# Differential attention on one core: the shift of four units of a head, divided by columns between VectorE and GpSimd

### Which function is being tuned?

```python
energy = jnp.einsum('bqhad,bkhad->bahqk', qd, kd)       # a: two maps per head
causal = jnp.triu(jnp.ones((s, s), dtype=bool), 1)
energy = jnp.where(causal, NEG, energy)
scores = jax.nn.softmax(energy / np.sqrt(D), axis=-1)
diff = scores[:, 0] - lam * scores[:, 1]
diff = jnp.where(causal, NEG, diff)
diff = jax.nn.softmax(diff, axis=-1)
att = jnp.einsum('bhqv,bvhd->bqhd', diff, v)
```

### What does the change do?

In the units of tiles 7, 6, 5 and 4, the last 3, 3, 2 and 1 blocks of 128 columns are shifted and scaled by GpSimd. VectorE keeps the first 5, 4, 4 and 4 blocks. GpSimd's part stands in its queue behind the scaling of the following unit and waits for the maximum of the difference. TensorE waits for it before the second chunk of a unit. The units of tiles 0 to 3 stay as they are.

```diff
+POOL_BLOCKS = {7: 3, 6: 3, 5: 2, 4: 1}
...
+        s_dif2 = sem("later_columns_shifted")
...
+                def shift_rest(h, u):
+
+                    b, t = u % UB, TILES[u]
+                    rest = ex[b][0][:, (t + 1 - POOL_BLOCKS[t]) * P:(t + 1) * P]
+                    pool.wait_ge(s_dmax, 8 * h + u + 1)
+                    pool.tensor_scalar(rest, rest, dmax[:, b:b + 1], zrec[:, b, 0:1], ALU.subtract, ALU.mult).then_inc(s_dif2, 1)
+
                 def head(h, hh, last):
                     for u in range(8):
                         scale(h, u)
+                        if u % 2 == 1:
+                            shift_rest(h, u - 1)
...
                         pe.wait_ge(s_pt, Q0CH + NCH * h + i0 + c + 1)
+                        if c == 1:
+                            pe.wait_ge(s_dif2, 4 * h + u // 2 + 1)
...
-                    b, n = u % UB, (TILES[u] + 1) * P
+                    b, n = u % UB, (TILES[u] + 1 - POOL_BLOCKS.get(TILES[u], 0)) * P
                     e0 = ex[b][0][:, 0:n]
                     dve.wait_ge(s_dmax, 8 * h + u + 1)
                     dve.tensor_scalar(e0, e0, dmax[:, b:b + 1], zrec[:, b, 0:1], ALU.subtract, ALU.mult).then_inc(s_dif, 1)
```

### What did one profiled run look like?

One profiled execution on the slowest core, in us unless ns is written; L12 is line 12 of the kernel. 1 busy time (PEld: TensorE's weight loads), 2 busy tenths in 40 slices (PEclk: granted clock), 3 DMA queues, 4 the chain that ended last, 5 costly groups with the idle time before them and its releaser, 6 DMA issues.

```text
span 795.6 us, 14603 instructions
## 1 busy us (share of the span) xinstructions
PE 702.0 (88%) x4876; PEld 588.5 (74%) x4876; DVE 600.9 (76%) x1515; ACT 486.5 (61%) x1132; POOL 400.5 (50%) x618
## 2 busy tenths in 40 slices
PE   4889999957769999999999999999995888999996
PEld 4689999954456677666767766676774758999996
DVE  5846675635969999999999999999996775666751
ACT  2235565521477888787887878888885134556551
POOL 1543224325536667676666766666761045432342
PEclk9989999986959999999999999999999769999999
DMA  9967648950000000000000000000000024875411
GB/s 206 349 196 220 196 139 248 253 143 9 0 1 2 1 1 1 2 1 1 1 1 2 2 1 2 1 1 1 2 1 1 27 73 153 241 207 165 142 18 14
DMA packets 47088, 60.17 MB, mean 76 GB/s; under 512 B 6351, under 2 KB 41377, under 8 KB 47008
## 3 DMA queue, kind: packets, MB, share of 16 engines
q1 hardware_dynamic: 38576, 51.01, 20.6%
q0 software_dynamic: 8448, 8.35, 5.8%
HBM read 44.67 MB, written 17.90 MB: 79 GB/s over the span
## 4 chain that ended last, share of the span: by engine, by line
PE 57%; DVE 14%; ACT 13%; issue 10%; POOL 3%; DMA 3%; POOLq 0%; SPq 0%; DVEq 0%; ACTq 0%
PE ps L997 9%; ACT exps_ L714 8%; PE ps L958 7%; DVE nmax L1255 6%; PE ps L875 5%; PE ps L876 5%; PE ps L877 5%; PE ps L972 5%; PE ps L859 4%; PE ps L858 4%; PE ps L857 4%; POOL dispatched L500 3%; DVE exps_ L1275 2%; ACT weightsT L728 2%; PE ps L810 1%
## 5 line engine op out<-in xcount | busy, mean ns | idle before, releaser
L714 ACT ACTIVATE exps_<-ps,nmax 128x1024 f32<-128x1024 f32 (+7 forms) x256 | 191.0, 746 | 46.9 <-DVE nmax L1255 46.7
L1255 DVE TENSOR_REDUCE nmax<-ps 128x1 f32<-128x1024 f32 (+7 forms) x256 | 190.7, 745 | 32.3 <-PE ps L959 32.3
L573 POOL TENSOR_SCALAR exps_<-exps_,zlam,zrec 128x1024 f32<-128x1024 f32 (+7 forms) x128 | 121.2, 947 | 114.9 <-DVE zrec L1261 113.2
L958 PE MATMUL ps<-kst,qst 128*128 128x512 f32 (+3 forms) x384 | 131.3, 407 | 24.1 <-ACT exps_ L714 23.2
L997 PE MATMUL ps<-weightsT,vst 128*32 128x128 f32 x1152 | 149.2, 275 | 0.3 <-ACT weightsT L728 0.3
L997 PEld LDWEIGHTS ps<-weightsT,vst 128*32 128x32 f32 x1152 | 115.2, 109 | 20.2 <-issue 11.0
L1179 DVE SCALAR_TENSOR_TENSOR hlo<-ps,hhi 128x320 fp32r<-128x320 f32 x128 | 62.8, 492 | 76.3 <-ACT hhi L640 76.2
L875 PE MATMUL ps<-w2hi,hhi 128*128 128x256 f32 x384 | 109.2, 284 | 0.9 <-ACT ysb L648 0.9
L876 PE MATMUL ps<-w2lo,hhi 128*128 128x256 f32 x384 | 107.7, 281 | 0.0
L877 PE MATMUL ps<-w2hi,hlo 128*128 128x256 f32 x384 | 107.7, 280 | 0.0
L972 PE MATMUL ps<-const,exps_ 128*128 128x128 f32 x576 | 98.1, 280 | 6.7 <-DVE exps_ L1275 6.7
(11 more groups left out here) (145 smaller groups left out, 1347.5 us busy)
## 6 DMA issues: line engine op xcount, KB each, us to landing
w1raw<-in_L_ffn_w SPq DMA_DIRECT2D x16, 1024.0 KB, 5.3
w2raw<-in_L_ffn_w SPq DMA_DIRECT2D x16, 1024.0 KB, 9.0
dispatched<-zeros SPq DMA_DIRECT2D x2, 2580.0 KB, 19.6
dsp<-dispatched SPq DMA_DIRECT2D x14, 258.0 KB, 5.1
dsp<-dispatched SPq DMA_DIRECT2D x14, 129.0 KB, 5.2
x<-in_L_attn_x SPq DMA_DIRECT2D x2, 512.0 KB, 5.2
x<-residual SPq DMA_DIRECT2D x8, 128.0 KB, 2.4
out<-x SPq DMA_DIRECT2D x2, 512.0 KB, 3.9
```

The costliest lines, as they stand in the source:

```text
L573: pool.tensor_scalar(e1, e1, zlam[:, b:b + 1], zrec[:, b, 1:2], ALU.mult, ALU.mult).then_inc(s_scaled, 1)
L714: act.activation(ex[u % UB][s][:, 0:n], score_region(u, s)[:, 0:n], ACT.Exp, bias=nmax[:, u % UB, s:s + 1], scale=1.0, accum_out=zsum[:, u ...
L958: pe.matmul(o[:, a:b], q, keys, start=True, stop=(b < n))
L1255: dve.tensor_reduce(nmax[:, u % UB, s:s + 1], score_region(u, s)[:, 0:n], AX_X, ALU.max, negate=True).then_inc(s_nm, 1)
```

### How long did it take before?

| | |
|---|---|
| median of 3 runs | 800.96 us (798.21 to 802.17) |
| profiled execution | 797.4 us, span 795.6 us |
| PE busy | 702.0 us, 88% of the span |
| DVE (VectorE) busy | 600.9 us, 76% |
| ACT (ScalarE) busy | 486.5 us, 61% |
| POOL (GpSimd) busy | 400.5 us, 50% |
| L1275, the shift, 128 times | 75.9 us, mean 593 ns |
| L573, the scaling on GpSimd, 128 times | 121.2 us, mean 947 ns |

### What was predicted before the run?

VectorE, busy most of every head but also waiting for TensorE's scores, was not taken to set the pace alone. Losing 0.2 us a head at the largest unit's shift, 3 to 4 us in 16 heads, gave 804 us, range 797 to 813.

### Faster or slower?

New time over old: 1.0123, so slower.

The changed kernel takes 810.15 us (median of 4 runs, 809.54 to 810.33), the kernel before 800.21 us (4 runs). The ratio is 1.0123 with a 95% interval of 1.0096 to 1.015: slower by 10 us, about 0.6 us for each of the 16 heads. The profiled span went from 795.6 to 807.7 us.

A forecast was written before the change was run, and what follows sets the result against it.

The forecast's parts named there:

- the 3 to 4 us of the sum: Forecast loss over 16 heads: at the largest unit's shift, 0.17 us saved turns into 0.2 us lost a head.
- VectorE's shorter shifts stand mostly in front of waits: Shifts ending earlier only lengthen VectorE's waits for TensorE's scores; of perhaps 0.6 us gained a head, 0.17 lies on the path.
- the shift of the largest unit loses 0.2 us a head: VectorE's part would be held about 0.4 us until GpSimd's is done, turning 0.17 us saved into 0.2 lost.
- the collisions at the other units are mostly absorbed: The other three shifts collide with GpSimd too, mostly before absorbing waits; later copies and masks behind them got no price.
- GpSimd's four parts cost 2.3 us a head: Four more GpSimd operations a head, 0.67 us for 384 columns, less for smaller ones; its idle time would cover them.

### Why the forecast of a loss held, and where its reasons failed

**The main cause.** GpSimd's part of the last divided unit, 128 columns and 1.09 us, stands in GpSimd's queue ahead of the mask and the scaling of the next head's first unit. In the timeline of one passage the scaling of 1024 columns (1.20 us) therefore starts 1.08 us after the reciprocal's start instead of 0.34, and is in full course when VectorE begins the subtraction of 512 columns. That subtraction reads two maps in SBUF and does not get through beside it: it ends 0.53 us after the scaling, and takes 1.56 us instead of 0.79. These 0.77 us arrive in full at the next head: a head of the two profiled executions took 24.14 us instead of 23.32, and up to the subtraction only 0.05 of the difference had arisen. It was so in 13 of the 15 passages between heads, and 13 times 0.77 us are 10.0 us. In the two others the subtraction went first, took 0.69 and 0.68 us, and held the scaling (1.71 and 1.73 us); the head with the latter took 23.22 us. Four runs show the cause too. With this one unit left whole the kernel took 800.88 us (ratio 1.0002); with this one alone divided, 812.27 us; with nothing divided but an unrelated GpSimd operation of 1.17 us at this place, 811.2 us; and with everything divided but the scaling held until the subtraction was done, 803.22 us, against 799.65 us of the kernel before. What makes these last 3.6 us was not tried by itself.

The Trainium skill, in "SBUF — State Buffer", section "SBUF: two separate sides", says that when a VectorE instruction with two SBUF inputs meets a GpSimd instruction that reads SBUF, whichever starts first holds the shared pair of ports for its whole length while the other is fully blocked. By that rule the subtraction would do its columns only after the scaling, and the traces agree: its end lies 0.53 to 0.54 us behind the scaling's in one passage each of six kernels. The passage with the scaling of 1.73 us would be the same rule with the other one first.

**The time and its direction.** 804 us were forecast, with a range of 797 to 813, and slower than before; 810.15 us were measured. The loss was three times the 3 to 4 us of the sum, because the sum priced another place. The direction was right for a reason that measured next to nothing, and that the time fell into the range was luck.

**That VectorE's shorter shifts stand mostly in front of waits.** This held. The shifts of 896 and 768 columns went from 0.75 and 0.67 us to 0.54 as 512 columns (the mean of all shifts of that width), and with the three largest units divided the time did not move.

**That the shift of the largest unit loses 0.2 us a head.** This step failed by its size. The shift of 640 columns was held beside GpSimd's part and took 0.84 us, 0.04 us more than the 1024 columns before. The saving was eaten, as expected, but little more: with the three largest units divided the time was 0.02% longer, with an interval of -0.09 to 0.13%.

**That the collisions at the other units are mostly absorbed.** This is the step that failed in kind. The forecast said that the masks and copies behind GpSimd's parts would come later, and gave this no price, since VectorE waits 0.91 us behind the shift of 640 columns. That wait was still there in the changed kernel, 0.87 to 0.90 us in most heads, so the shift was absorbed. It did not help GpSimd, whose queue was needed right behind it for an operation that blocks the next subtraction. The price of this place was 0.77 us in 13 of 15 passages, not nothing. Time that VectorE waits for TensorE is not time in which GpSimd may be late.

**That GpSimd's four parts cost 2.3 us a head.** They took 5.8 us. The price came from the scaling, which is two multiplications; with two multiplications in the part as well, 384 columns took 0.77 us instead of 1.65. With them the kernel took 807.9 us (ratio 1.0093 instead of 1.0123), so the operation's form explains about a quarter of the loss.

### What carries over to other kernels?

Work that is moved to an idle engine delays everything behind it in that engine's queue. Look at what stands next in the queue and which operation of another engine it will then overlap, not only at whether the moved work itself ends in time. Where VectorE and GpSimd meet in SBUF, compare the ends of the two operations in the timeline: a constant distance between them suggests that the one is held by the other, even where it costs nothing yet, as in the kernel before. And price an operation by rows of the same operation, not only of the same width.

### What did the runs show of the hardware?

- GpSimd's subtraction and multiplication in one operation takes 1.09, 1.37 and 1.65 us for 128, 256 and 384 columns of float32; two multiplications take 0.74 (beside a shift), 0.55 and 0.77 us.
- VectorE's shift of 640 columns was held for a part only of such a long operation: GpSimd's began at 477.33 us and took 1.65 us, the shift began at 477.49 and was done after 0.84 us, 0.65 us before GpSimd's. The multiplications alone left the same shift at 0.85 us. So only some of the 1.65 us seems to keep VectorE out; which part was not tried.
- Which of two such operations goes first can't be told from small distances of their recorded starts: with the scaling recorded 0.15 to 0.18 us ahead the subtraction was held and took 1.56 to 1.58 us, with 0.14 and 0.03 us ahead it took 0.68 and 0.69 us and the scaling was held.
- Waiting on purpose can pay: the scaling that was made to wait for the subtraction, 1.17 us in the passage looked at, gave back most of the loss, 803.22 us with the wait; the change took 810.15 us without it.
